# A two-layer graph network on one Trainium2 core: sixteen static edge groups with fp32 rows in the second layer

## The diff under test

The 12 static slots of a bucket become 16, the 27 dense tiles 24, and of the dense tiles 4 instead of 3 are fetched early, so that 20 instead of 24 are gathered in the last stage. A bucket is worked in four parts (4 slots and 6 dense tiles each) instead of three. A group's rows come from two tiles instead of three: for each group 256 rows of `h` from the group's first node on are loaded as fp32. The picks multiply fp32 one-hots with fp32 rows, 16 groups into PSUM banks of four groups each, which ScalarE copies to SBUF in one instruction a part; VectorE's additions of three bf16 parts and the splitting of the rows at the start of the stage are gone. The spread of the node numbers is one matmul a group instead of two. The rows fetched early in the dense stage no longer stay on chip: they go to a DRAM table (`early_rows`), a bucket at a time, and are loaded back in the last stage.

```diff
-BLOCKED = 12
+BLOCKED = 16
 PER_WINDOW = 3
-DENSE_TILES = 27
-BLOCKS = 3
-HELD_TILES = 26
-EARLY_TILES = 3
-LOW_QUADS = 4
+DENSE_TILES = 24
+BLOCKS = 2
+EARLY_TILES = 4
+LOW_QUADS = 5
+EARLY_AT = 7
+EACH_QUAD = 3
...
+    early_rows = nc.dram_tensor("early_rows", [NB, P, EARLY_TILES * F], FP32).ap()
...
+                    def store_early(q):
+
+                        if isinstance(q.c, int) and q.c <= EARLY_AT:
+                            return
+                        for k in range(EACH_QUAD):
+                            b = EACH_QUAD * q.c + (k - EACH_QUAD * (EARLY_AT + 1))
...
+                            sp.wait_ge(early_in[g], 8 * EARLY_TILES * q.c
+                                       - 8 * EARLY_TILES * (EARLY_AT - 1 + q.h))
+                            sp.dma_start(early_rows[bass.ds(b, 1), :, :].rearrange("b p m -> (b p) m"),
+                                         early_room[g][:, :, :].rearrange("p j f -> p (j f)"))\
+                                .then_inc(early_out[g], 16)
...
                     def gather_early(b):
+                        g = room_of(b)
+                        gate(pool, early_out[g], 16 * early_buckets(g).index(b), pool_passed)
                         for j in range(EARLY_TILES):
                             pool.indirect_dma_start(
-                                pre_rows[j][:, b, 0:F], None, h1_low,
+                                early_room[g][:, j, :], None, h1_low,
                                 bass.IndirectOffsetOnAxis(ap=pre_at[:, b, j:j + 1], axis=0),
-                            ).then_inc(pre_in, 16)
-
-                    each_quad = -(-NB // (NQ - LEAD))
+                            ).then_inc(early_in[g], 16)
...
-                PARTS = 3
+                PARTS = EARLY_TILES
...
-                held = tensor(ctx, "g_held", [P, HELD_TILES, 3, F], BF16)
-                pick = [tensor(ctx, f"g_pick{e}", [P, PW, BLOCKS, P], BF16) for e in range(2)]
+                early_row = [tensor(ctx, f"g_early_row{h}", [P, PARTS, F + 1]) for h in range(2)]
+                held = tensor(ctx, "g_held", [P, BLOCKED, BLOCKS, F])
+                pick = [tensor(ctx, f"g_pick{e}", [P, PW, BLOCKS, P]) for e in range(2)]
...
-                pw = [bank(ctx, f"g_pw{j}", [P, 3, F]) for j in range(2)]
+                pw = [bank(ctx, f"g_pw{e}", [P, PW, F]) for e in range(2)]
...
+                    def load_held(w):
+                        at = sp.value_load(win_at[0:1, w:w + 1], min_val=0, max_val=N - BLOCKS * P)
+                        sp.dma_start(held[:, w, :, :], h1_table[bass.ds(at, BLOCKS * P), :]
                                      .rearrange("(t p) f -> p t f", p=P)).then_inc(held_in, 16)
...
+                    def take_rows(q, r):
...
+                        n, e = step(q, r), even(q, r)
+                        act.wait_ge(picked, n + 1)
+                        after(act, win_summed, n - 1)
+                        nc.scalar.copy(win_row[e][:, :, 0:F], pw[e][:, :, :]).then_inc(copied, 1)
...
                         for j in range(PW):
                             at = slice(r * PW + j, r * PW + j + 1)
-                            nc.tensor.matmul(sp_[e][:, j, :], in_tile[q.h][:, at].to_broadcast([P, P]),
-                                             ident_b[:, :], start=True, stop=False)
-                            last = nc.tensor.matmul(sp_[e][:, j, :], of_tile[q.h][:, at].to_broadcast([P, P]),
-                                                    ident_b[:, :], start=False, stop=True)
+                            last = nc.tensor.matmul(sp_[e][:, j, :], in_win[q.h][:, at].to_broadcast([P, P]),
+                                                    ident_b[:, :], start=True, stop=True)
...
                     def pick_rows(q, r, j):
 
                         n, e = step(q, r), even(q, r)
-                        tile = pe.value_load(win_tile[0:1, r * PW + j:r * PW + j + 1], min_val=0,
-                                             max_val=HELD_TILES - BLOCKS)
                         if j == 0:
                             pe.wait_ge(pick_ready, n + 1)
-                        after(pe, reduced, PW * n + j - 1)
+                            after(pe, copied, n - 1)
                         for i in range(BLOCKS):
-                            last = nc.tensor.matmul(
-                                pw[j % 2][:, :, :].rearrange("p s f -> p (s f)"), pick[e][:, j, i, :],
-                                held[:, bass.ds(tile + i, 1), :, :].rearrange("p t s f -> p (t s f)"),
-                                start=(i == 0), stop=(i == BLOCKS - 1))
-                        last.then_inc(picked, 1)
+                            last = nc.tensor.matmul(pw[e][:, j, :], pick[e][:, j, i, :],
+                                                    held[:, r * PW + j, i, :],
+                                                    start=(i == 0), stop=(i == BLOCKS - 1))
+                        if j == PW - 1:
+                            last.then_inc(picked, 1)
...
                         for r in range(PARTS):
-                            pick_rows(q, r, 0)
-                            pick_rows(q, r, 1)
-                            sum_dense(q, r, 0)
-                            pick_rows(q, r, 2)
-                            sum_dense(q, r, 1)
-                            pick_rows(q, r, 3)
-                            sum_dense(q, r, 2)
+                            for j in range(PW):
+                                pick_rows(q, r, j)
+                            for i in range(3):
+                                sum_dense(q, r, i)
                             spread_nodes(*later(q, r))
                             sum_windows(q, r)
...
-                    def add_parts(q, r, j):
-
-                        n, e = step(q, r), even(q, r)
-                        if j == 0:
-                            after(dve, win_summed, n - 1)
-                        dve.wait_ge(picked, PW * n + j + 1)
-                        nc.vector.tensor_reduce(win_row[e][:, j, 0:F],
-                                                pw[j % 2][:, :, :].rearrange("p s f -> p f s"),
-                                                axis=AX.X, op=ALU.add).then_inc(reduced, 1)
```

More of the change, by code:

```diff
@@ L602, in _ @@
                 chain.link(nc.vector.tensor_scalar(
-                    win_first[:, :],
+                    win_at[:, :],
                     dst_i[0:1, blocked_at].rearrange("p (w m) -> p w m", w=BLOCKED)[:, :, 0],
[L605 to L612, removed]
+                    0.0, float(N - BLOCKS * P), ALU.max, ALU.min))
+                chain.link(nc.vector.tensor_copy(win_first_f[:, :], win_at[:, :]))
                 dve.nop().then_inc(first_ready, 1)
@@ L1893, in resnorm_gnn @@
                 h1 = [tensor(ctx, f"h1{h}", [P, 4, F]) for h in range(2)]
+                early_room = [tensor(ctx, f"early_room{g}", [P, EARLY_TILES, F])
+                              for g in range(2 * EACH_QUAD)]
                 zstat, zmom = tensor(ctx, "zstat", [P, 4, 6]), tensor(ctx, "zmom", [P, 4, 2])
@@ L1911, in resnorm_gnn, with room_of, early_buckets @@
                 low_stored = [sem(ctx, f"h1_low_stored{h}") for h in range(2)]
-                pre_in = sem(ctx, "pre_in")
+                early_in = [sem(ctx, f"early_in{g}") for g in range(2 * EACH_QUAD)]
+                early_out = [sem(ctx, f"early_out{g}") for g in range(2 * EACH_QUAD)]
                 z_step, y_step = sem(ctx, "z_step"), sem(ctx, "y_step")
                 block = ctx.enter_context(nc.Block())
+                def room_of(b):
+                    return EACH_QUAD * ((EARLY_AT + b // EACH_QUAD) % 2) + b % EACH_QUAD
+                def early_buckets(g):
+                    return [b for b in range(NB) if room_of(b) == g]
                 @block.sync
@@ L1944, in store_low @@
                                 .then_inc(low_stored[q.h], 16)
+                    def store_early(q):
[3 more added lines that the diff above has]
+                            b = EACH_QUAD * q.c + (k - EACH_QUAD * (EARLY_AT + 1))
+                            if isinstance(b, int) and b >= NB:
+                                return
+                            g = EACH_QUAD * ((q.h + 1) % 2) + k
+                            sp.wait_ge(early_in[g], 8 * EARLY_TILES * q.c
[3 more added lines that the diff above has]
+                                .then_inc(early_out[g], 16)
                     def body(q):
@@ L1950, in body @@
                         store_low(q.back(3))
+                        store_early(q)
                     quads(sp, body)
+                    for g in range(2 * EACH_QUAD):
+                        sp.wait_ge(early_out[g], 16 * len(early_buckets(g)))
                     for q in (Quad(NQ - 2, (NQ - 2) % 2), Quad(NQ - 1, (NQ - 1) % 2)):
@@ L1969, in gather_early @@
                     def gather_early(b):
+                        g = room_of(b)
+                        gate(pool, early_out[g], 16 * early_buckets(g).index(b), pool_passed)
```

(88 more changed lines are left out.)

59 lines of the change are left out of this document (26 added, 33 removed).

## What the kernel has to compute

```python
edge_index = jnp.stack([src, dst])                    # dst is sorted
x = _layernorm(x + _L0_gnn_ref(x, edge_index, ...))   # first layer, four views
# second layer
row, col = edge_index[0], edge_index[1]
deg = segment_sum(edge_weight, row, num_segments=12500)
deg = jnp.where(deg < 0.5, deg + 1.0, deg)
h = relu(x @ W.T + b)
out = segment_sum((edge_weight / deg[row])[:, None] * h[col], row, num_segments=12500)
x = _layernorm(x + out)
```

## Where the time went without the edit

| | |
|---|---|
| time, median of 3 (lowest to highest) | 4603.95 us (4598.59 to 4607.48) |
| span of the profiled execution | 4587.1 us |
| PE, PEld busy | 3470.5 us (76%), 2895.8 us (63%) |
| DVE, ACT busy | 3716.1 us (81%), 2273.3 us (50%) |
| POOL busy | 3084.3 us (67%) |
| dense stage and last stage meet at | about 3065 us |
| first pick matmul of the last stage starts at | 3095.55 us |
| PE, DVE, ACT, POOL busy in 3160 to 4540 us | 1209.3, 1201.1, 619.3, 1041.3 of 1380 us |

### Its profile

How to read it: one execution, slowest core, us unless ns; L and a number is a source line. 1 busy time by engine, 2 the same in 40 slices (tenths; PEclk the granted TensorE clock), 3 DMA queues, 4 the chain that set the end, 5 groups by cost and what they waited for, 6 DMA issues and landing times. The chain is left out here.

```text
span 4587.1 us, 106714 instructions
## 1 busy us (share of the span) xinstructions
PE 3470.5 (76%) x25519; PEld 2895.8 (63%) x25519; DVE 3716.1 (81%) x10412; ACT 2273.3 (50%) x5788; POOL 3084.3 (67%) x3150
## 2 busy tenths in 40 slices
PE   6477777777777774499889548859888888888888
PEld 4355555555555553488888437747777777777777
DVE  2888888888888888988888766658888888888887
ACT  3455555555555554477777324434444444444443
POOL 3577777777777775366677303657777777777775
PEclk9788888888888887799999879979999999999999
DMA  5333333333433333377777855542222222222222
GB/s 145 98 109 107 109 109 108 107 107 109 109 109 109 109 109 77 104 205 208 203 206 206 234 162 156 168 125 62 62 62 63 63 61 62 62 63 62 60 63 52
DMA packets 524577, 516.19 MB, mean 113 GB/s; under 512 B 292085, under 2 KB 422977, under 8 KB 524503
## 3 DMA queue, kind: packets, MB, share of 16 engines
q1 hardware_dynamic: 380662, 275.56, 21.2%
q0 software_dynamic: 100432, 205.17, 18.5%
q10 hardware_dynamic: 43409, 34.61, 2.4%
HBM read 345.17 MB, written 169.87 MB: 112 GB/s over the span
## 5 line engine op out<-in xcount | busy, mean ns | idle before, releaser
L2393 POOL DMA_INDIRECT edge_room<-h_table,g_at_dst x1176 | 1124.3, 956 | 370.5 <-issue 334.9
L847 POOL DMA_INDIRECT w_src_row<-node_table,w_at_src x1099 | 1105.2, 1006 | 339.4 <-issue 266.4
L1559 PE MATMUL w_pw<-w_weighed,w_row_in 128*128 128x224 f32 x3140 | 625.7, 356 | 170.1 <-ACT w_weighed L1526 107.7
L1559 PEld LDWEIGHTS w_pw<-w_weighed,w_row_in 128*128 128x128 f32 x3140 | 583.7, 190 | 212.0 <-issue 178.7
L1572 POOL DMA_INDIRECT w_row_in<-node_table,w_at_late x471 | 482.2, 1024 | 250.5 <-issue 195.3
L2503 PE MATMUL g_ps<-edge_room,g_same 128*128 128x129 f32 x4704 | 620.6, 280 | 0.0
L2503 PEld LDWEIGHTS g_ps<-edge_room,g_same 128*128 128x128 f32 x4704 | 582.6, 194 | 39.4 <-issue 7.7
L958 PE MATMUL w_pr<-ident_b,w_slots 128*56 128x128 bf16 x1570 | 167.1, 246 | 504.5 <-ACT w_apart L900 465.9
L2484 PE MATMUL g_pw<-g_held,g_pick 128*128 x1764 | 390.7, 331 | 201.9 <-DVE edge_room L2625 85.3
L2601 DVE TENSOR_SCALAR g_same<-g_iota_f,g_lo,g_record 128x256 f32<-128x256 f32 x1323 | 483.3, 420 | 0.0
L958 PEld LDWEIGHTS w_pr<-ident_b,w_slots 128*56 128x56 bf16 x1570 | 108.5, 118 | 569.8 <-ACT w_apart L900 486.0
(11 more groups left out here) (331 smaller groups left out, 6813.8 us busy)
## 6 DMA issues: line engine op xcount, KB each, us to landing
gathered<-w_src_row SPq DMA_DIRECT2D x157, 462.0 KB
w_row_in<-gathered SPq DMA_DIRECT2D x157, 462.0 KB
aggT<-w_total SPq DMA_DIRECT2D x157, 224.0 KB
aggT<-w_zeros ACTq DMA_DIRECT2D x157, 159.5 KB
a_in<-aggT SPq DMA_DIRECT2D x50, 500.0 KB
a_again<-aggT SPq DMA_DIRECT2D x24, 1024.0 KB, 7.0
edge_room<-h_table,g_at_dst POOLq DMA_INDIRECT x1176, 2.5
w_src_row<-node_table,w_at_src POOLq DMA_INDIRECT x1099
```

Of the source, the lines that this page charges most:

```text
L847: pool.indirect_dma_start(src_row[q.h][:, k, :], None, node_table, bass.IndirectOffsetOnAxis(ap=at_src[q.h][:, k:k + 1], axis=0),).then_in ...
L1559: last = nc.tensor.matmul(pw[b % 4][:, :, :], row_in[s][:, b % 2 * TPU + k, 0:F], weighed[b % 4][:, k, :, :], start=(k == 0), stop=(k == T ...
L2393: pool.indirect_dma_start(h_row[r][:, j, 0:F], None, h1_table, bass.IndirectOffsetOnAxis(ap=at_dst[r][:, j:j + 1], axis=0),).then_inc(rows ...
```

## A guess before measuring

GpSimd was taken to bound the last stage before, TensorE after: 28.4 against 30.4 us a bucket, 98 us over 49 buckets. With some 10 us won before the first pick and about 15 us given back: 4512 us, range 4460 to 4565.

## Measured

The kernel now needs 3.1% less time.

| | before | after |
|---|---|---|
| time, median (lowest to highest) | 4601.27 us (4596.41 to 4607.48) | 4460.89 us (4458.33 to 4463.49) |
| ratio, 95% interval | | 0.9694 (0.968 to 0.9707) |
| span of the profiled execution | 4587.1 us | 4456.7 us |
| start to the first view load of the dense stage | 2682.8 us | 2687.0 us |
| dense stage, first view load to last store of `h` | 379.7 us | 417.5 us |

The kernel is 3.1% faster. The medians differ by 140.4 us and the two profiled spans by 130.4 us, mostly because the profiled execution of before was shorter than each of its timed runs; the stages are read from the spans. Of the 130.4 us the last stage gives 168.7 us, 3.4 us for each of the 49 buckets, and the dense stage takes 37.8 us back.

The account below looks back on a forecast made before the run.

Parts of the forecast that it names:

- The last stage is paced by GpSimd, TensorE is close behind: Last stage before: GpSimd's 24 gathers make 30.3 us a bucket; TensorE needs 25 us plus 3.7 us of waits.
- TensorE becomes the bound at 28.4 us: Last stage after: TensorE's passes make 27.2 us a bucket, with 1.2 us of waiting 28.4 against 30.4 us.
- the 1.2 us kept for the part in which VectorE also finishes the bucket before: Last stage after: wait left to TensorE in that part, 1.2 us a bucket on top of 27.2 us.
- Waits for VectorE's reductions vanish: Last stage: VectorE drops twelve reductions of 0.55 us, so TensorE no longer waits for them; before, waits added 3.7 us a bucket.
- Mostly in GpSimd's idle time, about 15 us given back, some 10 us won before the first pick: Dense stage: 49 more early gathers, 62 us, mostly hidden, about 15 us lost; no splitting of held rows, some 10 us won.
- The strongest other way: GpSimd lags in the dense stage, match and pick wait for each other in every part: about 4630 us; slower had 0.10.

## Looking back

### Why the prediction was right in its direction, and where its steps failed

The forecast was 4512 us in a range of 4460 to 4565; measured were 4460.89 us, at its lower edge. That the time lies inside is in part luck, because two misses went opposite ways: the last stage won 169 us where 98 were forecast, and the dense stage and the start of the last stage gave back 34 us where 5 were forecast. Without the second miss the time would have been near 4432 us, below the range.

**The main cause.** The last stage, which works 49 buckets of source nodes one after another, fell from 1491.6 to 1322.8 us, 30.4 to 27.0 us a bucket. Before, two bounds of the same height held it: GpSimd's 24 gathers (indirect DMAs) at 1.26 us, and TensorE's queue, which stood still in every bucket until VectorE had reduced the rows that the one-hot matmuls, the picks, had fetched (80 us in 44 such waits, one a bucket, with shorter ones for VectorE's making of the one-hot matrices and for the instructions between picks). The change lowered both. With the new picks but 24 gathers a bucket the stage took 1479.2 us, and with 21 gathers but the old picks 1486.5 us, so either half alone won 12 us at most.

| last stage, a bucket | old picks with VectorE's reductions | new picks |
|---|---|---|
| more gathers (24) | 30.4 us | 30.2 us |
| fewer gathers (21 old, 20 new) | 30.3 us | 27.0 us |

**"The last stage is paced by GpSimd, TensorE is close behind": half right.** It was said that GpSimd waited for almost nothing, which is so, and that TensorE needed 25 us of passes and 3.7 us of waits in a bucket of 30.4 us, so that it had slack. It had none: its sums over gathered rows never waited for a gather (0.0 us of idle time before them in 1400 us), and 169 of the 170 us that its picks waited there ended on VectorE or in its own queue. Had GpSimd alone set the pace, TensorE would have waited for rows, as it did with the new picks and 24 gathers (110.5 us in 1340 us). The missing 1.6 us (the trace has TensorE busy for 26.6 us of a bucket, not 25) are, by an estimate from its timeline, the ends of passes before each wait, which the profile counts as busy: one pick started 1.06 us after the pick before it, whose work takes 0.44 us, and only 0.40 us of the rest is listed as waiting; 0.2 us at each of some seven waits a bucket make 1.5 us. An engine none of whose waits ends on the engine that never pauses is a bound of its own. The misreading did no harm here, since the change moved both.

**"TensorE becomes the bound at 28.4 us": right engine, size off.** It is the bound: its weight loads fill 98% of the stage. The bucket takes 27.0 us. The fp32 pass was priced at 0.117 us from a row of 16 weight loads in 1.87 us. That span counts the last load whole, though the next group overlaps it: in the changed kernel such a row shows the same 1.87 us, and the next group starts after 1.79 us. So the pass was misread, it did not get faster; it takes 0.112 to 0.113 us in an unbroken queue, and a part takes 6.53 instead of 6.8 us, 1.1 us a bucket. Of the 1.2 us kept for the part in which VectorE also finishes the bucket before, 0.6 us were used, and the end of the stage adds 0.3 us a bucket. Together 1.4 us a bucket or 70 us, which is why the last stage won 169 and not 98 us. The other engines came out as forecast: in 27.0 us VectorE was busy for 18.9 us (19 forecast) and ScalarE for 20.5 us (21).

**"Waits for VectorE's reductions vanish": right.** TensorE's picks waited 169.8 us in 1400 us before and 16.6 us in 1240 us after, and none of that for a reduction or a copy. It matters little who copies: with VectorE doing the copies instead of ScalarE the stage was 21.7 us longer, a fraction of what had been won. How much of the gain is due to one copy a part in place of four reductions, and how much to VectorE's lighter load, no run separated.

**"Mostly in GpSimd's idle time, about 15 us given back, some 10 us won before the first pick": this step failed.** The dense stage grew by 37.8 us, and only 3.7 us were won before the first pick: the splitting of the rows kept on chip went, but the first pick then waited 21.2 us for the 16 loads of the groups' rows, which the forecast left out. GpSimd's idle time in the dense stage lay mostly before the early gathers begin (12 to 15 us for each quad of four tiles); once they ran, it had 1 to 3 us a quad to spare, and a fourth gather for each of three buckets costs 3.8 us. The view loads moved from 14.3 to 16.6 us apart. A second cause was not foreseen at all: the new stores to DRAM stand ahead of the next quad's load on SyncE's queue, and they wait there for the gathers to land (46.0 us in 15 waits), so that GpSimd's lateness reaches the load. With three early gathers instead of four the stage was 12.5 us shorter, with the stores moved behind that load 10.1 us, with both 26.6 us; some 11 us stay unexplained. The Trainium skill (Perfetto Trace Analysis, "DMA Optimizations") suggests keeping loads and stores on different issuing engines; that was not tried, but the move within one queue points the same way.

**The strongest other way** had GpSimd fall behind in the dense stage and hold up its loads, which happened, and, in the last stage, picks and VectorE's making of their matrices waiting for each other in every part, which did not: three of four parts run without a gap.

### What to carry to other kernels

Before taking work off the engine that never pauses, see what the waits of the next one end on: if none ends on the first, the second is a bound of its own, removing one bound wins almost nothing (12 us and 5 us here), and only a change that moves both pays (169 us). Price a pass from the start of one group to the start of the next, not from the span of a group. Look at what stands on an in-order queue behind a fine-grained handshake: with two banks and a reduction needed two picks back, all of TensorE's work stopped for 1.9 us a bucket; with one bank for the four groups of a part, one copy at the part's end and a lighter VectorE it stops for 0.4 us. Work moved to an earlier stage has to be priced at the rate of the stretch in which it will run, and stores added to a queue delay the loads behind them, the more so when the stores themselves have to wait.

### What the runs showed of the hardware

A group's rows cost TensorE the same picked as fp32 from two tiles as in three bf16 parts from three: 256 rows by four fp32 passes took 0.45 us (16 passes in 1.79 us for four groups), 384 rows by three bf16 passes of 384 columns 0.44 us. For each 128 rows fp32 is the dearer, 0.22 against 0.15 us; the groups that fit into two tiles pay for it. The price of an indirect DMA on GpSimd was nearly the same in the dense and the last stage and with 20, 21 and 24 gathers a bucket: 0.95 to 0.97 us, and about 0.30 us before the next.
